# Products of message windows taken inside the edge batches, with the scaling moved to the node rows

## The edit

- The sums of a group go to a ring of two chunks instead of a store of all. Once a chunk of three groups is full, TensorE multiplies it by Wm within the edge batches, each type on its own (in two steps: two types, then the third). ScalarE copies the products and issues their store: rows of 3 x 256, unscaled.
- The feed-forward's weights, the mixing rows and the first rows of xn are loaded during the batches, in the room that the store of sums has left.
- After the last batch the heads and tails are fetched as rows of 3 x 256, scaled and summed over the types by DVE, and TensorE adds them up for the nodes that windows share; these totals go to a tensor of their own.
- A tile of nodes gathers its rows of 3 x 256; DVE multiplies them by factors of the node's batch, type and head, and adds the three types. A second gather fetches the totals, which GpSimd adds to xn.
- The stage of scaling, products and stores after the batches is gone.

```diff
-        ustore = big.take(NG, C, 2 * KW)
-        kv_at = big.at
+        u_buf = big.take(2, C, CG * 2 * KW)
+        p_buf = big.take(2, PW)
...
+                def load_part(i):
+                    what, j = parts[i]
+                    if what == "fw1":
+                        ins = sp.dma_start(fw1[:, j, :], a["L0_ffn_w1"][j * P:(j + 1) * P, :])
+                    elif what == "fw2":
+                        ins = sp.dma_start(fw2[:, j * FS:(j + 1) * FS, :],
+                                           a["L0_ffn_w2"][j * FS * P:(j + 1) * FS * P, :].rearrange("(j p) d -> p j d", p=P))
+                    elif what == "mix":
+                        t, n = MIX_PARTS[j]
+                        ins = sp.dma_start(rows_c[:, t:t + n, :], mix_d[t * P:(t + n) * P, :].rearrange("(t p) d -> p t d", p=P))
+                    else:
+                        ins = sp.dma_start(xn[:, j, :], xn_d[j * P:(j + 1) * P, :])
...
+                    if 0 <= b - LOAD_AT < len(parts):
+                        load_part(b - LOAD_AT)
...
+                    at_least(act, pp, 2 * (ck - 1))
                     act.wait_ge(ud, g + 1)
-                    act.activation(ustore[:, g, :, :].rearrange("p c (g k) -> p c g k", g=2),
+                    act.activation(u_buf[:, ck % 2, :, at:at + 2 * KW].rearrange("p c (g k) -> p c g k", g=2),
                                    sums_of(g).rearrange("p (c g k) -> p c g k", c=C, g=2)[:, :, :, 0:KW], ACT.Copy
                                    ).then_inc(ue, 1)
+
+                def keep_part(n, slot, half):
+                    if half == 0:
+                        return act.activation(p_buf[0:n, slot, 0:2 * D], ps[0][0:n, :], ACT.Copy)
+                    return act.activation(p_buf[0:n, slot, 2 * D:3 * D], ps[0][0:n, 0:D], ACT.Copy)
+
+                def keep_products(step):
+                    ck, half = step // 2, step % 2
+                    act.wait_ge(pp, step + 1)
+                    if half == 0:
+                        at_least(act, p_st[ck % 2], 16 * (ck // 2))
+                    keep_part(columns(ck), ck % 2, half).then_inc(pk, 1)
+                    if half == 1:
+                        store_products(ck)
+
+                def store_products(ck):
+                    n, at = columns(ck), W_AT + ck * CR
+                    act.wait_ge(pk, 2 * ck + 2)
+                    act.dma_start(sum_d[at:at + n, :], p_buf[0:n, ck % 2, :]).then_inc(p_st[ck % 2], 16)
...
+                def multiply(to, u, n, types):
+                    for j, t in enumerate(types):
+                        for ch in range(C):
+                            ins = pe.matmul(to[0:n, (j * C + ch) * P:(j * C + ch + 1) * P],
+                                            u[:, ch, 0:n * ETY].rearrange("p (m t) -> p m t", t=ETY)[:, :, t],
+                                            bd_m[:, t, :], start=True, stop=True)
+                    return ins
+
+                def products_by_type(step):
+                    ck = step // 2
+                    pe.wait_ge(ue, CG * ck + chunk_groups(ck))
+                    at_least(pe, pk, step)
+                    multiply(ps[0], u_buf[:, ck % 2, :, :], columns(ck), ((0, 1), (2,))[step % 2]).then_inc(pp, 1)
...
                     target_rows(2 * b + 1)
                     turn_sums(2 * b - 4)
+                    for step in steps_at(2 * b - 4):
+                        products_by_type(step)
...
+                def factors_of_nodes(k):
+                    pe.wait_ge(s_inb, k)
+                    of_tile = in_batch[0:NB, :].rearrange("b (p t) -> b p t", t=NT)
+                    for t in range(NT):
+                        v, j = fac_ps[t // FIRST], t % FIRST
+                        ins = pe.matmul(v[:, j * TH:(j + 1) * TH], of_tile[:, :, t], facT[0:NB, :], start=True, stop=True)
+                        if t in (FIRST - 1, NT - 1):
+                            ins.then_inc(s_fp, 1)
...
-            def scale(eng, k, ch):
-                n, g0 = unit_groups(k), k * UN
-                return eng.tensor_tensor(stg[k % 2][:, ch, :, 0:n * RW].rearrange("p t (g m) -> p t g m", g=n),
-                                         ustore[:, g0:g0 + n, ch, :].rearrange("p g (m t) -> p t g m", t=ETY),
-                                         fsp[:, ch, :, g0:g0 + n].rearrange("p t (g m) -> p t g m", m=1)
-                                         .to_broadcast([P, ETY, n, RW]), ALU.mult)
...
+                sp.wait_ge(s_facT, 1)
+                for i in range(2):
+                    sp.wait_ge(p_st[i], 16 * ((NCK + 1 - i) // 2))
+                sp.dma_start(heads[0:HW, :, :], sum_d[W_AT:PR, :].rearrange("(m p s) d -> s p m d", m=2, s=WN)[0]
+                             ).then_inc(s_heads, 16)
...
-                for k in range(NU):
-                    sp.wait_ge(ck_kept, chunks_through(k))
-                    ck0 = k * (UN // CG)
-                    full = sum(1 for ck in range(ck0, chunks_through(k)) if chunk_groups(ck) == CG)
-                    if full:
-                        sp.dma_start(agg_d[W_AT + ck0 * CR:W_AT + (ck0 + full) * CR, :].rearrange("(c p) d -> p c d", p=CR),
-                                     keep[0:CR, k % 2, 0:full, :]).then_inc(ck_st[k % 2], 16)
-                    else:
...
-                sp.wait_ge(s_totalst, 32)
+                    sp.wait_ge(s_totalk, m + 1)
+                    sp.dma_start(tot_d[1 + m * HW:1 + (m + 1) * HW, :], total[0:HW, m, :]).then_inc(s_totalst, 16)
...
+                def load_tails(m):
+                    pool.indirect_dma_start(tails[0:HW, m, :], None, sum_d[:, :],
+                                            bass.IndirectOffsetOnAxis(ap=tail_i[0:HW, m:m + 1], axis=0)).then_inc(s_tails, 16)
...
+                def gather_products(t):
                     if t >= NT:
                         return
-                    at_least(pool, g1, t - GR + 1)
-                    pool.indirect_dma_start(ga[:, t % GR, :], None, agg_d[0:W_HALF if t < EARLY else AR, :],
+                    at_least(pool, g1, t - PG + 1)
+                    pool.indirect_dma_start(pg[:, t % PG, :], None, sum_d[:, :],
                                             bass.IndirectOffsetOnAxis(ap=node_i3[:, t:t + 1], axis=0)
-                                            ).then_inc(ga_in[t % GR], 16)
+                                            ).then_inc(pg_in[t % PG], 16)
+
+                def gather_totals(t):
+                    if t >= NT:
+                        return
+                    at_least(pool, xt, t - GR + 1)
+                    pool.indirect_dma_start(tg[:, t % GR, :], None, tot_d[:, :],
+                                            bass.IndirectOffsetOnAxis(ap=tot_i3[:, t:t + 1], axis=0)
+                                            ).then_inc(tg_in[t % GR], 16)
+
+                def add_totals(t):
+                    if t >= NT:
+                        return
+                    k = t % GR
+                    pool.wait_ge(tg_in[k], 16 * (t // GR + 1))
+                    if t < GR:
+                        pool.wait_ge(s_loaded, 16 * LOADS)
+                    else:
+                        pool.wait_ge(xn_in[k], 16 * (t // GR))
+                    pool.tensor_tensor(xn[:, k, :], xn[:, k, :], tg[:, k, :], ALU.add).then_inc(xt, 1)
...
-                for ck in range(NCK):
-                    k, n = ck // (UN // CG), chunk_groups(ck) * RW
-                    act.wait_ge(ck_ps, ck + 1)
-                    at_least(act, ck_st[k % 2], 16 * (k // 2))
-                    act.activation(keep[0:n, k % 2, ck % (UN // CG), :], ps[4 + ck % 4][0:n, 0:D], ACT.Copy).then_inc(ck_kept, 1)
...
-                for ck in range(NCK):
-                    k, n, at = ck // (UN // CG), chunk_groups(ck) * RW, ck % (UN // CG) * CR
-                    if ck < 3:
-                        pe.wait_ge(ue, NG - 2 + ck)
-                    at_least(pe, ck_kept, ck - 3)
-                    for ch, scaled in enumerate((sc_first, sc_second)):
-                        pe.wait_ge(scaled, k + 1)
-                        for t in range(ETY):
-                            ins = pe.matmul(ps[4 + ck % 4][0:n, ch * P:(ch + 1) * P], stg[k % 2][:, ch, t, at:at + n],
-                                            bd_m[:, t, :], start=(t == 0), stop=(t == ETY - 1))
...
+                def scaled_halves(rows_in, event, done):
+                    if done is s_hs:
+                        dve.wait_ge(s_hgf, 1)
+                        dve.wait_ge(event, 16)
+                    else:
+                        dve.wait_ge(event, 32)
+                    v = rows_in[0:HW, :, :].rearrange("p m (j d) -> p (m j) d", d=DK)
+                    ch(dve.tensor_tensor(v, v, hgf_ps.rearrange("p (j d) -> p j d", d=1).to_broadcast([HW, 2 * TH, DK]), ALU.mult))
+                    v = rows_in[0:HW, :, :]
+                    ch(dve.tensor_tensor(v[:, :, 0:D], v[:, :, 0:D], v[:, :, D:2 * D], ALU.add))
```

(117 more changed lines are left out.)

469 lines of the change are left out of this document (261 added, 208 removed).

## What the kernel has to compute

```
for t in range(3):                                  # edge types
    Ke, Ve = Ks @ Wa[t], Vs @ Wm[t]                 # rows of the source nodes, per head
    scores = sum(Ke * Qt, -1) / sqrt(32) * pri[t]   # Qt: rows of the target nodes
    w = softmax(where(type == t, scores, -inf), axis=0)      # over all edges
    msgs += where(type == t, w * Ve, 0)
agg = segment_sum(msgs, tgt)                        # sum of the messages of a node
gnn = layernorm(agg + xn) * g + b
x = x + gnn + mix(xn)                               # mix: a linear attention block
f = layernorm(x)                                    # then a routed feed-forward:
x = x + scatter(top_k(f @ wr), (gelu(f @ w1 + b1) @ w2 + b2) * weight) + f
```

## Baseline

| | us |
|---|---|
| time before, median of 3 runs | 1047.38 (1046.52 to 1052.79) |
| the profiled execution | 1047.45 |
| its span | 1045.7 |
| busy PE, PEld | 875.6 (84%), 632.8 (61%) |
| busy DVE, ACT, POOL | 805.4 (77%), 588.5 (56%), 640.6 (61%) |
| moved by DMA | 189.90 MB, mean 182 GB/s |

### Its profile

The page is one execution under the profiler, slowest core; times in us unless marked ns, Lnnn a source line. Parts: engine busy times, 40 slices in busy tenths (PEclk is TensorE's granted clock), DMA queues, the critical chain, the costliest instruction groups (busy, mean ns, idle before and its releaser), DMA issues.

```text
span 1045.7 us, 18181 instructions
## 1 busy us (share of the span) xinstructions
PE 875.6 (84%) x5053; PEld 632.8 (61%) x5053; DVE 805.4 (77%) x1708; ACT 588.5 (56%) x1534; POOL 640.6 (61%) x818
## 2 busy tenths in 40 slices
PE   4989999999837777777777778777688989999998
PEld 3776778787624444444444444444446987888886
DVE  6764788888648899898888988998786886986441
ACT  2655999998436666666666666666563223222221
POOL 4605787887677777777777777777770156762000
PEclk9999999999957878888878887878878999999999
DMA  9822344434488888888888888888871762210020
GB/s 285 263 84 91 127 157 146 154 140 149 161 254 245 255 246 252 251 247 253 247 248 253 247 253 249 249 251 250 250 220 50 208 205 84 81 32 1 1 96 28
DMA packets 112092, 189.90 MB, mean 182 GB/s; under 512 B 18187, under 2 KB 80734, under 8 KB 111990
## 3 DMA queue, kind: packets, MB, share of 16 engines
q0 software_dynamic: 38992, 129.87, 39.7%
q1 hardware_dynamic: 69718, 55.57, 17.5%
q10 hardware_dynamic: 3280, 3.28, 0.9%
HBM read 154.21 MB, written 34.44 MB: 180 GB/s over the span
## 4 chain that ended last, share of the span: by engine, by line
PE 44%; POOL 35%; issue 13%; DVE 4%; DMA 2%; ACT 1%; DVEq 0%; SPq 0%; ACTq 0%; POOLq 0%
POOL big L1426 35%; PE ps L2353 8%; PE ps L2366 8%; PE ps L922 4%; PE ps L2317 3%; PE ps L933 2%; PE ps L910 2%; PE ps L961 2%; PE ps L986 2%; PE ps L856 2%; PE ps L1007 1%; PE ps L836 1%; PE ps L973 1%; PE ps L1008 1%; DMA agg_scratch<-big 1%
## 5 line engine op out<-in xcount | busy, mean ns | idle before, releaser
L1426 POOL DMA_INDIRECT big<-kv_scratch,src_i x392 | 371.2, 947 | 119.1 <-issue 118.8
L1622 PE MATMUL ps<-wmix,edge 128*64 128x256 f32 x784 | 136.1, 479 | 40.3 <-DVE wmix L1811 23.0
L1605 PE MATMUL ps<-edge 64*128 64x256 f32 x784 | 150.9, 517 | 16.4 <-DMA edge<-q_scratch 12.9
L1751 DVE TENSOR_TENSOR big<-big,ps 128x1024 f32<-128x1024 f32 x98 | 119.6, 1220 | 49.1 <-DMA big<-kv_scratch,src_i 45.2
L1605 PEld LDWEIGHTS ps<-edge 64*128 64x128 f32 x784 | 88.9, 244 | 57.4 <-issue 45.5
L1758 DVE TENSOR_REDUCE ps<-big 128x32 f32<-128x1024 f32 x98 | 119.6, 1220 | 0.1
L1622 PEld LDWEIGHTS ps<-wmix,edge 128*64 128x64 f32 x784 | 60.8, 165 | 95.7 <-DVE wmix L1811 48.0
L1811 DVE TENSOR_TENSOR wmix<-big,ps 128x1024 f32<-128x1024 f32 x98 | 115.1, 1215 | 0.7 <-PE ps L1622 0.7
L1501 ACT ACTIVATE edge<-edge 128x64 f32<-128x64 f32 x392 | 102.8, 334 | 0.0
L2279 ACT ACTIVATE big<-ps,fb 128x256 f32<-128x256 f32 (+2 forms) x104 | 39.5, 462 | 101.3 <-PE ps L2353 101.3
L2353 PE MATMUL ps<-big 128*128 128x256 f32 (+2 forms) x416 | 90.3, 374 | 2.8 <-ACT big L2266 2.8
(11 more groups left out here) (348 smaller groups left out, 1784.8 us busy)
## 6 DMA issues: line engine op xcount, KB each, us to landing
edge<-q_scratch SPq DMA_DIRECT2D x196, 64.0 KB
big<-kv_scratch,src_i POOLq DMA_INDIRECT x392
edge<-key_scratch SPq DMA_DIRECT2D x98, 64.0 KB
agg_scratch<-big SPq DMA_DIRECT2D x16, 252.0 KB
xn_scratch<-big ACTq DMA_DIRECT2D x5, 640.0 KB, 5.6
mix_scratch<-big SPq DMA_DIRECT2D x25, 128.0 KB, 1.7
big<-xn_scratch SPq DMA_DIRECT2D x25, 128.0 KB, 2.5
edge<-in_x SPq DMA_DIRECT2D x24, 128.0 KB, 2.3
```

What stands on the lines that cost most here:

```text
L1426: pool.indirect_dma_start(kv_slots[s][:, k, :], None, kv_d[0:N, :], bass.IndirectOffsetOnAxis(ap=src_i[:, e:e + 1], axis=0)).then_inc(got[ ...
L1605: ins = pe.matmul(qr_ps[g % 2][:, (2 * hg + k) * D:(2 * hg + k + 1) * D], ohT[64 * hg:64 * hg + 64, g % 2, k * P:(k + 1) * P], qwin[64 * h ...
L1622: ins = pe.matmul(sums_of(g)[64 * hg:64 * hg + 64, :], oneh[:, s, k, hg * 64:hg * 64 + 64], msg[:, g % MRING, 2 * hg + k, :], start=(k == ...
L1751: dve.tensor_tensor(k_rows, k_rows, qr_ps[g % 2].rearrange("p (k d) -> p k d", d=D), ALU.mult).then_inc(pr, 1)
```

## Measured

New time over old: 1.032, so slower.

The changed kernel takes 1082.74 us (median of 9 runs, 1079.78 to 1086.75) against 1049.58 us for the kernel before on the same chip (10 runs, 1046.52 to 1052.79). The ratio is 1.032, with a 95% interval of 1.030 to 1.034: slower, and above the predicted range. The profiled execution took 1079.53 us, its span 1077.8 us, 32.1 us more than before.

The account below looks back on a forecast made before the run. GpSimd's gathers bound the edge batches until about 799 us; after a serial stretch, the feed-forward, paced by TensorE, would become bound by DVE and GpSimd. -25 + 23 + 5 = +3 us gave 1050 us, range 1028 to 1072.

Parts of the forecast that it names:

- -25 for the stage that goes: Behind the batches: a shorter chain starts the feed-forward 21 us earlier, and about 4 us of totals leave TensorE's feed-forward time.
- +23 for the slower pairs: Feed-forward: pairs of tiles go from about 8.4 us, paced by TensorE, to near 10.5; eleven pairs cost 23 us.
- +5 for the batches: Edge batches: stores add 12.6 MB and loads about 6 MB, DMA share rises to 0.91 to 0.97, an estimated 5 us.
- The slowest course that the forecast named: DMA saturates in the batches, 10 us more, and DVE and GpSimd, waiting for each other, need 12 us a pair: 1076 us.
- side by side, in 10.5 us: Feed-forward: a pair of tiles becomes bound by DVE and GpSimd near 10.5 us; overlapping well at 9 us, near 1030.
- the forecast had 4.0: GpSimd's added normalising work per tile: a second gather of 1.3 us with its issue and an addition of about 0.7.
- The 4 us inside the feed-forward: Feed-forward: totals no longer summed there take about 4 us from TensorE's time.
- a chain of 32 us: Between batches and feed-forward: five DMA trips and some 18 us of engine work replace 53 us; feed-forward starts near 833.

## Review

### Why the prediction was wrong

**The main cause.** The kernel became 33.2 us slower because normalising a pair of tiles in the feed-forward now takes DVE and GpSimd longer (11.68 us) than TensorE takes for its products (8.31 us a pair before), and TensorE waits. With both additions to that work (the totals' gather and addition on GpSimd, the scaling and its additions on DVE) left out for 20 of 25 tiles, the kernel took 1050.50 us, a ratio of 1.0015 to the kernel before (0.9998 to 1.0033), against 1082.74 us with them. The feed-forward of the profiled executions took 191.8 us before, 223.2 after, and 190.4 without the two. The other two effects of the change, in the batches and behind them, nearly cancel: +8.1 and -7.4 us.

**The sum, term by term.** The forecast was 1050 us, from -25 for the stage that goes (21 of it by an earlier start of the feed-forward, 4 inside it), +23 for the slower pairs and +5 for the batches. Measured by the marks of the trace:

| us | forecast | measured |
|---|---|---|
| start of the feed-forward against the end of the batches | -21 | -7.4 |
| inside the feed-forward | -4 + 23 = +19 | +31.4 |
| edge batches | +5 | +8.1 |
| sum | +3 | +32.1 |

All three terms had the right sign, and all three were missed on the same side. The slowest course that the forecast named, 1076 us, already lay outside its range, which ended at 1072.

**The pairs.** That the pairs would leave TensorE's pace was right, and so, within some tenths of a us, was the work that each engine gets. The step that failed is the last one: that both engines would run their lists side by side, in 10.5 us. A pair took 11.68 us. Busy time of a pair, each worked out as the busy time in the stretch from 870 to 950 us, times the pair, over 80:

| kernel | pair, us | DVE busy | GpSimd busy |
|---|---|---|---|
| before | 8.31 | 6.9 | 5.6 |
| after | 11.68 | 10.5 | 10.0 |
| totals' gather and addition left out | 10.25 | 9.8 | 6.1 |
| scaling and its additions left out | 10.70 | 7.2 | 8.8 |
| both left out | 8.47 | 6.8 | 5.3 |

The table is rough, since the stretch begins with one longer pair in the changed kernel and in the runs with parts left out.

Scaling was forecast at 1.8 us of DVE for a tile; its three operations measure 0.94, 0.42 and 0.41 us. The totals add 3.5 us a pair to GpSimd (8.8 against 5.3) and about 0.6 us of issue for two more gathers; the forecast had 4.0. (The forecast took 1.3 us for a gather with its issue; 28.7 us for 20 gathers in the kernel before give 1.4.) These sizes hold.

Two things were missing. First, the waits in GpSimd's own queue, for issue ahead of its gathers and for totals to land. With DVE's scaling left out, GpSimd is busy for 9.3 us of a pair and idle for 1.9 (five whole pairs, 885.20 to 941.41 us, 11.2 us each; the next three are shorter, so that the mean of eight is 10.70). So GpSimd's queue alone would have held the pairs above 10.5 us. Second, the two engines slow each other: in the changed kernel GpSimd's busy time is 10.3 us a pair (five whole pairs, 884.29 to 943.92 us), 1.0 us more for the same operations, and 0.9 us of that is in its four square roots, 0.45 us each against 0.23. They grow where they meet DVE's instructions with two inputs in SBUF: a root on 128 values takes 0.26 us at 911.39 us, and 0.93 us beside the 768-wide multiplication, from 912.32 to 913.25 us, DVE's from 912.23 to 913.18. GpSimd's queue goes round in 11.8 us there (902.42 to 914.24), with 1.3 us of idle time.

That DVE and GpSimd would wait for each other was the forecast's own slow course, at 12 us a pair. The figure came out, and part of its reason; the other part, GpSimd's own waits, it did not name.

Of the 31.4 us, 27.0 fell on eight whole pairs, which took 93.4 us instead of 66.5; 3.4 lie ahead of them and 1.0 behind. The forecast counted eleven pairs at 2.1 us; it was fewer pairs at 3.4.

**No single engine.** With the totals' gather and addition alone left out the kernel took 1067.73 us, 15 us less, since DVE is full at 10.25 us a pair (busy for 76.79 of 80 us). With the scaling and its additions alone left out it took 1070.93 us, 12 us less, since GpSimd's queue, with its waits, is full at 10.70. With both left out 32 us came back. Only both together let TensorE pace the pairs again, at 8.47 us.

**The 4 us inside the feed-forward.** They were to come from the totals that TensorE no longer adds there. Those sixteen matmuls did take 3.5 us of TensorE before, from 859.46 to 862.95 us. But only 1.1 us of it came back at that place: from the first product of the first layer to the first of the second it now takes 7.9 us instead of 9.1, because the first 32 products take 6.7 us instead of 5.4 and TensorE then waits 1.2 us for ScalarE. With both additions to the normalising left out the whole feed-forward took 190.4 us against 191.8 before, so 1.4 us show at the end.

**The chain behind the batches.** The forecast replaced 53 us by a chain of 32 us, five DMA trips of 2 to 3 us and 18 us of engine work. Measured from the last copied sums to the first product it is 46.2 us (808.45 to 854.64), against 54.8 before (799.1 to 853.90). Four terms were too small or missing. The load of the heads took 4.75 us, not 2 to 3. The sixteen matmuls for the totals began at 826.5 us, behind the 50 small ones that make the factors of the nodes (813.28 to 825.4), though DVE had the heads scaled at 824.5; and they took 7.1 us at a granted clock of 0.52, where the sixteen of the kernel before, also 256 wide, took 3.5 us at 1.00. GpSimd issued five gathers of totals, 6 us, before its first addition. And from that addition to the first product the normalisation of the first tiles took 12.0 us (842.68 to 854.64), in steps that go to and fro between DVE and GpSimd. TensorE's granted clock from 815 to 853 us was 0.56, with TensorE busy for 17.40 of the 38 us: that is near the lower of its two levels, 1.2 GHz (the higher is 2.4). Before, it was busy for 34.49 us of the same stretch, at 1.00.

**The batches.** The direction was right (a DMA share of 0.94 against the forecast 0.91 to 0.97), the 8.1 us against 5 a little more; in three more runs with the same batches the last gather started 1.0 to 2.7 us later still. With each store of products issued twice the last gather started 24.4 us later, and the kernel took 1102.91 us. With two instead of six matmuls of a chunk left to TensorE it started no earlier (791.6 us, against 787.4). So more stores do lengthen the batches, and TensorE's products do not. Whether the stores do it by the load on the DMA or by the time they hold ScalarE's queue was not separated, and it stays open. How much is due to the stores, the moved loads, or the 612.5 KB load of the nodes' batch numbers is open too: without that last one the gather started 2.1 us earlier, and the time, 1081.73 us, lies inside the spread of the runs.

### What to carry to other kernels

Before work is moved out of a serial stage into a pipelined one, write down the list of each engine for one period there, and compare the longest with the pace. Count in each list the engine's own waits, for issue and for landings, and not only its busy time; and if two lists come within some per cent of each other, look in the trace for what their operations lose to one another before taking the longer one as the period. A gain of a shortened serial stage is only as large as its replacement is short, so count every hop between engines in the new chain with the durations that such hops have in the trace. Stores added to a stage whose DMA is already busy for 0.94 of the time are not free: doubling them moved the end of the stage by 24.4 us here.

### What the runs showed of the hardware

- A GpSimd square root on 128 x 1 values took 0.26 us at one place of a pair and 0.93 us when it started 0.09 us after a DVE multiplication of two SBUF tensors of 128 x 768 (0.95 us). With that multiplication and its two additions left out its mean from 870 to 930 us fell from 0.41 to 0.23 us; where GpSimd's additions were left out as well it was 0.29 us, so the mean depends on what else it meets. DVE suffers in turn: its addition at 843.55 us took 1.51 us beside three GpSimd additions that began at 842.68, and 0.42 us at 846.17 for the same line.
- In the edge batches, with gathers, loads and stores mixed, the DMA gave 283 GB/s at a share of 0.91 over 480 us, and 294 GB/s at 0.93 when 12 MB of stores were added. The most over 80 us (380 to 460 us) was 304 GB/s at 0.96, and 318 at 0.98 with the added stores.
- A gather of 128 rows held GpSimd's queue for 0.95 us and 0.30 us of issue in the batches; in one pair of the feed-forward, where DVE was nearly full, the four gathers held it for 0.94 to 1.34 us.
- Sixteen matmuls of 256 columns took 7.1 us at a granted clock of 0.52 and 3.5 us at 1.00.
